# Starting the first expert layer three slots earlier, in turn 5 instead of turn 6, beside the graph-attention turns

## The chip, the cores and the metric

The kernel runs on one core of one Trainium2 chip. The metric is the device time of one launch in microseconds. The engines are PE (TensorE), DVE (VectorE), ACT (ScalarE), POOL (GpSimd, which issues the indirect scatters) and SP (SyncE, which issues the plain loads and stores).

## The reference

`x` is 128 graphs of 64 tokens with 128 features, float32. Four residual blocks follow each other; each works on the layer norm of `x`.

```
x = x + gat(layernorm(x), adj)              # attention over each graph's neighbours, elu
x = x + moe0(layernorm(x))                  # 8 experts, hidden 512, relu, top 2 of 8
x = x + ggnn(layernorm(x), adj)             # 3 rounds of aggregation and a GRU cell
x = x + moe1(layernorm(x))                  # 16 experts, hidden 256, silu gate, top 2 of 16
```

The change lies in the first two blocks. In `moe0` each token is scored against 8 experts, its best two are picked, and `out = sum over the two of prob * (W2[e] @ relu(W1[e] @ t + b1[e]) + b2[e])`.

## The kernel before

**Tiles.** The 8192 tokens are 16 groups of 512 (four tiles of 128). One stage, `gat_and_experts`, does the attention block, the routing of `moe0` and its experts in one software pipeline of turns. Turn T does the attention of group T, the second layer norm and the turn-in of group T − 1, and the routing of group T − 2: `route` scores its tokens and picks experts, `place` turns the picks into row numbers (`slots`). GpSimd's `send_rows(T - 2)` then scatters the group's rows into `queue0`, a buffer in DRAM with one region for each expert: eight indirect scatters for a group, in segment 1 of turn T.

**Slots.** The experts' work is cut into 68 slots. Slots 0 to 55 are doubles: 256 queued rows of one expert. Slots 56 to 67 are pairs of single tiles of 128 rows. A slot p passes three steps in three segments that follow each other: TensorE transposes its rows (`a_ps_x<-ident,xq`, L1503), then does its up step (L1516, L1521 for singles), then its down step (L1532). VectorE copies the row numbers (`a_ids`, L1132) and the expert's up weights behind the transposes, and adds the bias to the result (`a_y`, L1161, L1165 for singles); GpSimd sends each slot's result to `result0` with two indirect scatters (L1006).

**Turns and segments.** A turn has four segments j = 0 to 3, and a segment carries one slot: `p = FOUR * T + j - FIRST_SLOT`. With `FIRST_SLOT = 24`, slot 0 is in segment 0 of turn 6. Turns below `EARLY` have no slots and use their own, shorter order of work. The order on every engine is written out by hand, and each engine works in order: what stands behind a waiting instruction waits too. On TensorE a segment does the transposes of slot p, the up step of p − 1 and the down step of p − 2, in this order, with the pieces of the attention between the segments. In segment 1 on VectorE `begin(now)` for the slot stands ahead of `place(two_back)`. On GpSimd, in segment 1:

```
if at_down:
    send_results(at_down)
if j == 1 and group(T - 2) is not None:
    send_rows(T - 2)
```

**Tables.** Which rows and which expert a slot takes is only known at run time. VectorE makes a table for four double slots at a time (`doubles_1`, `doubles_2`, `doubles_3`), batch b = T − 4 in turn T. SP's loop over the slots waits, ahead of slot 4b, for that table and for group b + 2 to have landed in `queue0`, then loads the slots' rows into `xq` (L968; four buffers, so a load also waits until the slot four places back has been begun):

```
if slot.double and p % FOUR == 0:
    batch = p // FOUR
    sp.wait_ge(tables.made, batch + 1)
    for s in range(0 if batch == 0 else batch + 2, batch + 3):
        wait_landed(sp, c, s % TURN, s // TURN + 1)
```

The tables of the single slots are made in turn 18 (`T == NG + 2`), and SP writes padding rows into the queue after slot 55's load. Behind this stage come the GRU stage and the second expert layer, which the change doesn't touch.

Of the kernel before, what the change touches and what calls it, by code (L numbers as in the profile page):

```python
# [29 lines left out]
FOUR = 4  # L30
DOUBLES = 56
SINGLES = 24
FIRST_SLOT = 24
EARLY = 6
OUT_BUFFERS = 8
NEG = -float(1 << 55)
EPS = 1e-5
# [19 lines left out]
def wait(eng, steps, name, s):  # L57

    if type(s) is int and s < 0:
        return  # L60
    eng.wait_ge(steps.sem, steps.upto(name, s))
# [735 lines left out]
def gat_and_experts(nc, c, x, adj, gat_w, gat_wT, gat_a2, gate_w, gate_b, weights, small_weights, up_b, down_b):  # L797
# [4 lines left out]
    with ExitStack() as ctx:  # L802
# [17 lines left out]
        pairs = DOUBLES + SINGLES // PAIR  # L820
        turns = -(-(pairs + 2 + FIRST_SLOT) // FOUR)
        tables = TokenTables(nc, ctx, c, E0)
# [46 lines left out]
        def scores_at(s):  # L869
            return ps_y[:, 0:G * E0] if s + 2 < EARLY else ps_o[:, 0, 0:G * E0]  # L870

        def ranks_at(s):
            return ps_y[:, G * E0:G * E0 + (G + 1) * E0] if s + 2 < EARLY else ps_o[:, 1, 0:(G + 1) * E0]

# [36 lines left out]
        def group(s):  # L911
            return s if 0 <= s < NG else None

        def slot_of(p):
            return Slot(p) if 0 <= p < pairs else None

        def stages(T, j):

            p = FOUR * T + j - FIRST_SLOT
            return slot_of(p), slot_of(p - 1), slot_of(p - 2)  # L920
# [98 lines left out]
        def _(v):  # L1019
# [19 lines left out]
            def stats(m, V, s):  # L1039
                for t in range(G):  # L1040
                    last = v.bn_stats(m.stats[:, t, :], c.x[:, s * G + t, :])
                last.then_inc(V.sem, 1)

            def aggregate(m, V, s):
                wait(v, V, "stats", s)
                alone(v, c)
                for t in range(G):
                    last = v.bn_aggr(m.mv[:, t, :], m.stats[:, t, :])
                last.then_inc(V.sem, 1)

            def shift(m, V, A, s):
                wait(v, A, "rstd", s)
                v.scalar_tensor_tensor(out=m.shift[:], in0=m.mv[:, :, 0], scalar=-1.0, in1=m.rstd[:],
                                       op0=ALU.mult, op1=ALU.mult).then_inc(V.sem, 1)

            def stats_1(s):
                v.wait_ge(arrived[s % TURN], 32 * (s // TURN + 1))
                alone(v, c)
                stats(norm1, VN1, s)

            def mask(s):
                wait(v, QX, "s", s - 2)
                v.tensor_scalar(neg[s % 2][:], adj_sb[:, s * G:(s + 1) * G, :], 0.0, NEG, ALU.is_le,
                                ALU.mult).then_inc(VM.sem, 1)

            def attend(s):
                wait(v, AE, "e", s)
                v.scalar_tensor_tensor(out=e[:], in0=e[:], scalar=0.2, in1=e[:], op0=ALU.mult,
                                       op1=ALU.max).then_inc(VA.sem, 1)
                wait(v, VA, "lrelu", s)  # L1070
                v.tensor_reduce(rowmax[:], e[:], AX.X, ALU.max).then_inc(VA.sem, 1)
                wait(v, VA, "max", s)
                v.tensor_tensor(e[:], e[:], bc(rowmax[:], N), ALU.subtract).then_inc(VA.sem, 1)
# [8 lines left out]
            def update(s):  # L1082
                xs = c.x[:, s * G:(s + 1) * G, :]
                wait(v, VU, "z", s)
                v.scalar_tensor_tensor(out=xz[:], in0=z[:], scalar=-1.0, in1=xs, op0=ALU.max, op1=ALU.add).then_inc(VU.sem, 1)
                wait(v, VU, "xz", s)
                wait(v, AZ, "elu", s)
                v.scalar_tensor_tensor(out=xs, in0=elu[:], scalar=1.0, in1=xz[:], op0=ALU.min, op1=ALU.add).then_inc(VU.sem, 1)
# [91 lines left out]
            for T in range(turns):  # L1180
                g, before_g, two_back, next_g = group(T), group(T - 1), group(T - 2), group(T + 1)
                batch = T - 4
                if T < EARLY:
                    stats_1(next_g)
                    aggregate(norm1, VN1, next_g)
                    if before_g is not None:
                        update(before_g)
                    shift(norm1, VN1, AN1, next_g)
                    if before_g is not None:
                        wait(v, VU, "x1", before_g)  # L1190
                        stats(norm2, VN2, before_g)
                        aggregate(norm2, VN2, before_g)
                    mask(next_g)
                    attend(g)
                    if before_g is not None:
                        shift(norm2, VN2, AN2, before_g)
                    if two_back is not None:
                        route(two_back)
                    mixed(g)
                    if two_back is not None:  # L1200
                        place(two_back)
                    if batch >= 0:
                        wait(v, VK, "carried", batch + 2)
                        tables.doubles_1(v, c)
                        tables.doubles_2(v, c)
                        tables.doubles_3(v, c, batch)
                    continue
                now, at_up, at_down = stages(T, 0)
                if two_back is not None:
                    route(two_back)  # L1210
                if now:
                    begin(now)
                rest(at_up, at_down)
                if before_g is not None:
                    update(before_g)
                if T == NG + 2:
                    tables.singles_1(v, c)

                now, at_up, at_down = stages(T, 1)
                if g is not None:  # L1220
                    attend(g)
                if now:
                    begin(now)
                if two_back is not None:
                    place(two_back)
                rest(at_up, at_down)
                if before_g is not None:
                    stats(norm2, VN2, before_g)
                    aggregate(norm2, VN2, before_g)
                if 0 <= batch < tables.batches:  # L1230
                    wait(v, VK, "carried", batch + 2)
                    tables.doubles_1(v, c)
                if T == NG + 2:
                    tables.singles_2(v, c)

                now, at_up, at_down = stages(T, 2)
                if before_g is not None:
                    shift(norm2, VN2, AN2, before_g)
                if now:
                    begin(now)  # L1240
                if next_g is not None:
                    stats_1(next_g)
                    aggregate(norm1, VN1, next_g)
                rest(at_up, at_down)
                if next_g is not None:
                    mask(next_g)
                if T == NG + 2:
                    tables.singles_3(v, c)
                if 0 <= batch < tables.batches:
                    tables.doubles_2(v, c)  # L1250

                now, at_up, at_down = stages(T, 3)
                if next_g is not None:
                    shift(norm1, VN1, AN1, next_g)
                if g is not None:
                    mixed(g)
                if now:
                    begin(now)
                if 0 <= batch < tables.batches:
                    tables.doubles_3(v, c, batch)  # L1260
                rest(at_up, at_down)
                if T == NG + 2:
                    tables.real_tiles(v, c)
                    v.wait_ge(c.prob_step, 1)
                    v.tensor_scalar(c.den[:], c.gap[:], 1.0, None, ALU.add)
                    v.drain()
                    v.reciprocal(c.prob[:, 0, :], c.den[:])
                    v.drain()
                    v.tensor_tensor(c.prob[:, 1, :], c.gap[:], c.prob[:, 0, :], ALU.mult)

        @block.scalar
        def _(act):
# [84 lines left out]
            for T in range(turns):  # L1357
                g, before_g, next_g = group(T), group(T - 1), group(T + 1)
                if T < EARLY:
                    copy_turned("x", g, xnT)  # L1360
# [69 lines left out]
        def _(pe):  # L1430
# [12 lines left out]
            def score_rows(s):  # L1443
                pe.wait_ge(turned_out, turn_of["r", s] + 1)
                if s + 2 < EARLY:
                    wait(pe, VK, "carried", s - 1)
# [8 lines left out]
            def project(s):  # L1455
# [12 lines left out]
                wait(pe, VU, "z", s - 1)  # L1468
                if s >= EARLY:
                    wait(pe, VS, "scores", s - 2)  # L1470
# [1015 lines left out]
```

## Time and profile before

| | |
|---|---|
| median of three runs | 1067.07 us (1066.52 to 1067.55) |
| profiled execution, its own time | 1067.07 us |
| its span in the trace | 1065.3 us |
| mean granted TensorE clock | 0.936 |
| TensorE busy with matmuls | 950.3 us, 89% of the span |
| VectorE, ScalarE, GpSimd busy | 766.1, 553.1, 592.7 us |

Times in the rows count from the start of the span. The granted clock is a share of 2.4 GHz, so 0.50 is 1.2 GHz. "[idle before <-releaser]" is how long the engine had been idle ahead of the instruction and what ended it.

### The profile page before, as it was taken

Reading aid. Unit: us, or ns where it says so; the run is one execution under the profiler, and the core shown is the slowest. Engines: PE = TensorE matmul, PEld = TensorE weight load, DVE = VectorE, ACT = ScalarE, POOL = GpSimd, SP = SyncE. Lnnn points to the kernel's source line nnn. Section 1 sums busy time; section 2 is a strip of 40 time slices with the busy share of each in tenths; the row PEclk is TensorE's granted clock in tenths of the full one; section 3 lists DMA queues with packets and bytes.
Section 4 is the critical chain, followed back from the end, with each engine's and each line's share of the span. In section 5 each row is a group of like instructions: output and inputs, shape, how many; then the busy total and the mean of one; then the engine's idle time right before and its main releaser. Section 6 shows DMA issues by size and latency. Waiting matters only on the chain. (4 is left out here: it accounts for less than half of the span.)

```text
span 1065.3 us, 24158 instructions
## 1 busy us (share of the span) xinstructions
PE 950.3 (89%) x6368; PEld 771.2 (72%) x6369; DVE 766.1 (72%) x2968; ACT 553.1 (52%) x1356; POOL 592.7 (56%) x625
## 2 busy tenths in 40 slices
PE   4676999999999996699999999999966899999970
PEld 3566999999989996355555555556535899999970
DVE  5567888888876663478898988989775555555558
ACT  4655665665553342355565655666524344444455
POOL 2155677777777754101355555555536777666670
PEclk9776999999999998699999999999986999999995
DMA  9611422222222422202303133040012643333349
GB/s 225 223 39 60 101 79 81 76 79 73 81 81 74 123 66 85 80 4 77 92 23 106 37 92 104 26 131 26 31 37 66 137 125 94 94 89 92 89 167 363
DMA packets 101512, 99.36 MB, mean 93 GB/s; under 512 B 32412, under 2 KB 86300, under 8 KB 101148
## 3 DMA queue, kind: packets, MB, share of 16 engines
q1 hardware_dynamic: 84252, 62.83, 21.3%
q0 software_dynamic: 17152, 35.29, 9.5%
q8 instruction: 44, 0.72, 0.3%
q14 instruction: 64, 0.52, 0.2%
HBM read 55.44 MB, written 42.62 MB: 92 GB/s over the span
## 5 line engine op out<-in xcount | busy, mean ns | idle before, releaser
L431 POOL DMA_INDIRECT queue<-rows,slots x256 | 260.4, 1017 | 161.5 <-issue 68.7
L2216 POOL DMA_INDIRECT result<-e_y,e_ids x144 | 144.0, 1000 | 57.2 <-issue 46.7
L1006 POOL DMA_INDIRECT result<-a_y,a_ids x136 | 134.4, 988 | 61.8 <-issue 37.2
L2247 PE MATMUL e_ps_h<-e_xT,e_up_of 128*128 128x128 f32 x1152 | 143.1, 278 | 3.0 <-DVE e_hT L2360 2.9
L2247 PEld LDWEIGHTS e_ps_h<-e_xT,e_up_of 128*128 128x128 f32 x1152 | 136.7, 195 | 3.7 <-issue 3.1
L1532 PEld LDWEIGHTS a_ps_y<-w_sb,a_hT 128*128 128x128 f32 x1088 | 131.2, 192 | 4.1 <-issue 1.3
L1532 PE MATMUL a_ps_y<-w_sb,a_hT 128*128 x1088 | 132.6, 275 | 1.1 <-DVE a_y L1165 1.1
L1516 PE MATMUL a_ps_up<-a_xT,a_up_of 128*128 128x256 f32 x448 | 106.7, 381 | 0.0
L2360 DVE TENSOR_TENSOR e_hT<-e_ps_h,e_gate 128x512 f32<-128x512 f32 x72 | 49.7, 690 | 73.6 <-ACT e_gate L2295 73.5
L2295 ACT ACTIVATE e_gate<-e_ps_h 128x512 f32<-128x512 f32 x72 | 43.0, 597 | 96.9 <-PE e_ps_h L2247 96.9
L1516 PEld LDWEIGHTS a_ps_up<-a_xT,a_up_of 128*128 128x128 f32 x448 | 80.7, 190 | 10.1
L1890 ACT ACTIVATE g_rg<-g_ps_r,g_bsum 128x512 f32<-128x512 f32 x48 | 32.9, 685 | 94.6 <-PE g_ps_n L1789 94.6
L284 POOL TENSOR_TENSOR g_head_rstd<-g_head_vare,half_neg 128x4 f32<-128x4 f32 x16 | 16.8, 1050 | 111.4 <-DVE g_head_vare L277 111.4
L1351 ACT ACTIVATE a_hT<-a_ps_up,b_sb 128x256 f32<-128x256 f32 (+1 forms) x160 | 60.2, 435 | 34.3 <-PE a_ps_up L1516 22.6
L2262 PE MATMUL e_ps_y<-w_sb,e_hT 128*128 x576 | 76.3, 276 | 0.0
L2262 PEld LDWEIGHTS e_ps_y<-w_sb,e_hT 128*128 128x128 f32 x576 | 70.4, 193 | 0.2 <-issue 0.2
L2317 DVE COPY e_up_of<-w_sb 128x512 f32 x144 | 60.1, 457 | 1.6 <-issue 0.6
L1146 DVE TENSOR_SCALAR a_hT<-a_ps_up,b_sb 128x256 f32<-128x256 f32 x112 | 49.0, 478 | 7.9 <-PE a_ps_up L1516 7.2
L1343 ACT ACTIVATE a_xT<-a_ps_x 128x256 f32<-128x256 f32 x68 | 25.8, 379 | 54.8 <-PE a_ps_x L1503 54.8
L1979 DVE SCALAR_TENSOR_TENSOR g_cand<-g_ps_hn,b_hh_sb,g_rg 128x512 f32<-128x512 f32 x48 | 35.8, 745 | 21.2 <-ACT g_rg L1890 21.0
L1782 PE MATMUL g_ps_r<-g_state,w_hh_sb 128*128 128x512 f32 x96 | 50.3, 606 | 0.0
L1783 PE MATMUL g_ps_z<-g_state,w_hh_sb 128*128 128x512 f32 x96 | 49.4, 596 | 0.0
(280 smaller groups left out, 2074.5 us busy)
## 6 DMA issues: line engine op xcount, KB each, us to landing
xq<-queue SPq DMA_DIRECT2D x168, 64.5 KB
g_y<-result SPq DMA_DIRECT2D x20, 512.0 KB, 4.1
xq<-queue SPq DMA_DIRECT2D x56, 129.0 KB
x_res<-x SPq DMA_DIRECT2D x16, 256.0 KB, 3.8
w_sb<-w SPq DMA_DIRECT2D x2, 2048.0 KB, 12.8
queue<-rows,slots POOLq DMA_INDIRECT x256, 2.4
w_sb<-w SPq DMA_DIRECT2D x16, 256.0 KB, 4.0
rows<-result SPq DMA_DIRECT2D x8, 512.0 KB, 7.9
```

Of the source, the lines that this page charges most:

```text
L431: pool.indirect_dma_start(out=queue, out_offset=bass.IndirectOffsetOnAxis(ap=c.slots[q][:, k, t:t + 1], axis=0), in_=c.rows[q][:, k, t, :] ...
L1006: pool.indirect_dma_start(out=c.result0, out_offset=bass.IndirectOffsetOnAxis(ap=ids[slot.k][:, t, :].bitcast(U32), axis=0), in_=y[slot.k] ...
L1351: last = act.activation(hT[slot.b][:, q * size:(q + 1) * size], ps_up[0][:, q * size:(q + 1) * size], ACT.Relu, bias=up_b[:, bass.ds(exper ...
L1516: last = pe.matmul(ps_up[half][:, q * DOUBLE:(q + 1) * DOUBLE], up_of[b][:, (2 * half + q) * P:(2 * half + q + 1) * P], xT[b][:], start=Tr ...
L1532: last = pe.matmul(ps_y[:, t * D:(t + 1) * D], hT[at_down.b][:, first:first + P], down[:, bass.ds(expert_of(at_down, t) * wide + q * P, P) ...
L1782: pe.matmul(ps_r[:], c.w_hh[:, 0:D], h[:], start=True, stop=False)
L1783: pe.matmul(ps_z[:], c.w_hh[:, D:2 * D], h[:], start=True, stop=False)
L2216: pool.indirect_dma_start(out=result, out_offset=bass.IndirectOffsetOnAxis(ap=ids[at_down.k][:, t, :].bitcast(U32), axis=0), in_=y[at_down ...
L2247: last = pe.matmul(ps_h[b][:, t, q * P:(q + 1) * P], up_of[at_up.k % 4][:, t, q * P:(q + 1) * P], xT[at_up.k % 4][:, t, :], start=True, st ...
L2262: last = pe.matmul(ps_y[b][:, t * D:(t + 1) * D], hT[at_down.k % 4][:, t, q * P:(q + 1) * P], down[:, bass.ds(e * (chunks * P) + q * P, P) ...
L2317: last = v.tensor_copy(up_of[now.k % 4][:, t, :], up[:, bass.ds(expert_of(0, t) * wide, wide)])
L2360: v.tensor_tensor(hT[at_up.k % 4][:], ps_h[at_up.k % 2][:, :, H1:2 * H1], gate[at_up.k % 4][:], ALU.mult).then_inc(hT_vec, 1)
```

## The change

Slot 0 moves from segment 0 of turn 6 to segment 1 of turn 5, and every slot with it: three segments earlier against the attention turns. Turn 5 becomes a mixed turn (`EARLY = 5`), so turn 4 is the only early turn that makes a table, batch 0. Batch 1's table is made in the mixed branch of turn 5. The number of unrolled turns falls from 24 to 23.

```
-FIRST_SLOT = 24
-EARLY = 6
+FIRST_SLOT = 21
+EARLY = 5
...
                     if two_back is not None:
                         place(two_back)
-                    if batch >= 0:
+                    if batch == 0:
                         wait(v, VK, "carried", batch + 2)
                         tables.doubles_1(v, c)
                         tables.doubles_2(v, c)
```

`EARLY` also picks which PSUM tile holds the scores and ranks of a group (`s + 2 < EARLY` takes `ps_y`, else `ps_o`), so group 3's move to `ps_o`, and with them two waits on TensorE that guard it.

## Rows read from the trace of the kernel before

**Rows 1.** The page: 40 slices of the span, busy tenths of TensorE, its granted clock.

```profile
PE   4676999999999996699999999999966899999970
...
PEclk9776999999999998699999999999986999999995
```

**Rows 2.** Windows: length, busy us (x count) of PE, PEld, DVE, ACT, POOL, clock, DMA share, GB/s.

```profile
112.96:287.09 174.13, 174.13 (x1402) 162.71 (x1401) 145.33 (x691) 103.45 (x271) 128.79 (x132) 1.00 0.24 76
287.09:351.05 63.96, 62.76 (x448) 58.32 (x445) 47.26 (x211) 27.66 (x70) 48.45 (x50) 1.00 0.27 84
```

**Rows 3.** Waits of SP's queue, 60 to 430 us: us in total, times, longest.

```profile
SPq L418 <- DMA queue<-rows,slots: 159.5, 32, 42.0
```

**Rows 4.** Timeline, TensorE: transposes of slots 1, 5, 9, 12, 37, 49, 52.

```profile
100.06 0.42 PE L1503 MATMUL a_ps_x<-ident,xq 128*128 128x128 f32 x2
...
120.54 0.42 PE L1503 MATMUL a_ps_x<-ident,xq 128*128 128x128 f32 x2
...
141.31 0.42 PE L1503 MATMUL a_ps_x<-ident,xq 128*128 128x128 f32 x2
...
155.75 0.42 PE L1503 MATMUL a_ps_x<-ident,xq 128*128 128x128 f32 x2
...
287.09 0.42 PE L1503 MATMUL a_ps_x<-ident,xq 128*128 128x128 f32 x2
...
339.86 0.38 PE L1503 MATMUL a_ps_x<-ident,xq 128*128 128x128 f32 x2
...
351.05 0.38 PE L1503 MATMUL a_ps_x<-ident,xq 128*128 128x128 f32 x2
```

**Rows 5.** Timeline, SP: loads of slots 0 to 3, 12, 16, 44, 52.

```profile
88.98 2.37 SPq L968 DMA_DIRECT2D xq<-queue  x4
...
140.97 0.33 SPq L968 DMA_DIRECT2D xq<-queue  x1
...
160.97 0.33 SPq L968 DMA_DIRECT2D xq<-queue  x1
...
306.90 0.33 SPq L968 DMA_DIRECT2D xq<-queue  x1
...
347.65 0.33 SPq L968 DMA_DIRECT2D xq<-queue  x1
```

**Rows 6.** DMA issues: KB each, median us from issue to landing.

```profile
a_w<-gat_w SPq DMA_DIRECT2D x1, 64.0 KB, 2.0
```

**Rows 7.** Timeline, TensorE: the first transposes of turns 6 and 7.

```profile
92.64 1.09 PE L1440 MATMUL a_ps_t<-ident,a_xn 128*128 128x128 f32 x4 [0.66 <-ACT a_rT L1308]
...
112.96 0.60 PE L1440 MATMUL a_ps_t<-ident,a_xn 128*128 128x128 f32 x4
```

**Rows 8.** TensorE's clock: timeline rows behind holes, then windows (columns of rows 2).

```profile
30.39 0.66 PE L1440 MATMUL a_ps_t<-ident,a_pbd 128*128 128x128 f32 x4 [1.92 <-ACT a_pbd L1331]
...
69.91 1.11 PE L1440 MATMUL a_ps_t<-ident,a_pbd 128*128 128x128 f32 x4 [3.70 <-ACT a_pbd L1331]
...
103.68 0.66 PE L1440 MATMUL a_ps_t<-ident,a_pbd 128*128 128x128 f32 x4 [1.48 <-ACT a_pbd L1331]
...
70.00:75.00 5.00, 5.00 (x24) 5.00 (x25) 2.22 (x19) 2.73 (x6) 2.87 (x3) 0.50 0.16 53
...
83.00:99.00 16.00, 11.88 (x68) 10.92 (x69) 9.56 (x64) 7.73 (x19) 7.10 (x9) 0.50 0.23 67
```

**Rows 9.** Timeline, turn 8: TensorE's up step, VectorE's bias and table.

```profile
141.57 1.89 PE L1516 MATMUL a_ps_up<-a_xT,a_up_of 128*128 128x256 f32 x8
...
145.39 0.43 DVE L1161 TENSOR_TENSOR a_y<-a_ps_y,b_sb 128x256 f32<-128x256 f32 x1 [0.89 <-PE a_ps_y L1532]
...
154.59 0.21 DVE L721 SCALAR_TENSOR_TENSOR tt_rows<-tt_row,tt_base,step_double 1x4 int32<-1x4 f32 x1
```

**Rows 10.** Timeline, GpSimd, turn 8: the first and the last of ten scatters.

```profile
146.59 0.96 POOL L1006 DMA_INDIRECT result<-a_y,a_ids  x1 [0.58 <-issue]
...
157.97 0.96 POOL L431 DMA_INDIRECT queue<-rows,slots  x1 [0.30 <-issue]
```

## The prediction, made before the changed kernel was seen

> **What bounds the kernel now.** I read the page's slices first: TensorE is busy nine tenths or more in slices 5 to 15 of 40 (107 to 400 us), at full clock, and has holes and a lower clock before them [rows 1]. The change touches the stage that ends near 420 us, so the rest of the page is left aside. Then the windows: from the start of turn 7 to that of slot 37, 112.96 to 287.09 us, TensorE is busy 174.13 of 174.13 us at granted clock 1.00 (2.4 GHz), and from there to slot 52 it is busy 62.76 of 63.96 us [rows 2]. So TensorE sets the pace of the mixed turns, and anything hidden behind it today costs nothing until it comes late. What is late next? The queue's own waits show it: SP waits 159.5 us, 32 times, for rows that the scatters write into queue0 [rows 3]. These waits do no harm today because SP asks well ahead of TensorE. How far ahead is the quantity that the change spends, and I took it from the start times of the slots' first transposes and of their loads.
>
> **How far ahead a load is today.** Slot 4b is the first that needs table b and the scattered rows of group b+2. That group is placed in segment 1 of turn b+4; the slot is in segment 0 of turn b+6 before, and in segment 1 of turn b+5 after. Take b = 3. Group 5's rows land and SP issues slot 12's load at 140.97; TensorE transposes slot 12 at 155.75 [rows 4, 5]. That is 14.78 us ahead. The slot moved to the earlier place would be wanted where slot 9 is now, at 141.31 [rows 4]: the cover shrinks by 14.44 to 0.34 us, and the load's own latency no longer fits into it.
>
> **The change part by part.**
>
> *Three slots earlier, at the end.* The 68 slots end three places sooner relative to the turns. From slot 49 to slot 52 TensorE takes 339.86 to 351.05, 11.19 us [rows 4]. That is the whole gain, and a later turn holding the same work can't add to it. One turn fewer is unrolled; the slots and their instructions are the same in number.
>
> *Turn 5 becomes a mixed turn.* Slot 0 stands in it at segment 1, ahead of that turn's second transposes, its mix and everything behind. Slot 0's load can't move: SP issues it at 88.98, when group 2's scatters (issued in turn 4, which stays as it is) have landed [rows 5]. Latency of such a load, L: it is not paired with its landing in the trace. The upper bound is slot 52: issued 347.65, transposed 351.05 with TensorE never idle, so at most 3.4 us [rows 4, 5]. Below, the nearest row is a 64 KB load with 2.0 us from issue to landing [rows 6]. I take 2.4, nearer to the lower end, because the load is twice as large but goes into a queue that has just been idle. By the Trainium skill, page DMA: Bandwidth & Descriptors, section Anatomy of one DMA, a DMA has a fixed cost of about 2 us plus its bytes at 436 GB/s; as an estimate that is 2.3 us here, and the sum would be 1 us shorter by it.
>
> So slot 0 begins at 88.98 + 2.4 = 91.4, and TensorE, in order, stands before it with the turn's first transposes, projection and ranks done. What is left of turn 5 (two up steps, one down step, three turns of GAT work) is today's stretch from slot 1 at 100.06 to turn 7's start at 112.96, 12.9 us, less one up and one down step, 3.8 us (141.57 to 145.39): 9.1 us at full clock [rows 4, 7, 9]. It would be 18.2 us at half clock, which TensorE has after a long idle stretch: 0.50 from 83 to 99 us today [rows 8]. I take 15.6 (some waits on ScalarE, most of it at half clock), which puts turn 6 at 107.0 instead of 92.64 [rows 7]. From a turn's start to its segment-1 slot is 120.54 − 112.96 = 7.6 us [rows 4, 7], so slot 4 begins at 114.6. Bounds: 100.5 + 7.6 = 108.1 and 109.6 + 7.6 = 117.2; slot 4's own load would allow 108.7.
>
> *The loop that closes in every turn after it.* Follow turn 8 today. The segment-1 slot's transposes start at 141.31; behind them TensorE does an up and a down step, and VectorE writes y at 145.39. GpSimd has that slot's two result scatters ahead of the group's eight row scatters, starts at 146.59, and issues ten at 1.26 us apart; the last starts at 157.97. SP issues the next table's first load at 160.97 [rows 4, 5, 9, 10]. Sum 19.66 us. Over turns 7 to 15, nine pairs, this distance is 19.6 to 21.4 with mean 20.0; the first is 120.54 to 140.97, the last 287.09 to 306.90 [rows 4, 5]. The table itself is ready at 154.59, before the rows, so it is not what is late [rows 9]. Today the load starts slot 4b of a turn and a half later and no loop exists. After the change the load belongs to the segment-1 slot of the very next turn, and that slot stands in front of the steps that release the next scatters. The period of a turn is then at least 20.0 + 2.4 = 22.4 us, against TensorE's 20.8 (141.31 − 120.54 [rows 4]). GpSimd's sixteen scatters, 16 × 1.26 = 20.2 us, fit into it, so it adds no backlog.
>
> The loop runs from slot 4 (turn 6) to slot 52 (turn 18): twelve turns. Nine of them cost 1.6 us more than today; the last three, where the GAT work thins out and today's pace is 17.6 us (52.77 for three, slots 37 to 49 [rows 4]), cost 4.8 each. Slot 52 begins at 114.6 + 12 × 22.4 = 383.4, against 351.05 [rows 4]: +32.4 us. The three slots gained are inside this difference.
>
> *Clock.* A wait of 1.6 us between full stretches: the nearest row is 1.48 us at 103.68, and the four transposes behind it take 0.66 us, as at full clock, not 1.11 [rows 8]. The three long waits are 4.8 us each, and after 3.70 us at 69.91 the clock is 0.50 from 70 to 75 us [rows 8]. So I charge the up and the down step behind the transposes of slots 44 and 48, inside the loop, at half clock (2 × 3.8 us more) and about 8 us of half clock behind slot 52, 4 us: together 11.6; bounds 0 and 14. Behind slot 52 TensorE runs back to back to the end today; pads, singles and their tables keep their distances.
>
> *The other edits with one answer.* `batch == 0` in place of `batch >= 0` only says that turn 4 is the one early turn with a table; batch 1's table moves into the mixed branch, 3 us of VectorE behind slots that wait anyway: 0, and still 0 if uncovered, since rows, not tables, are late. The change of which PSUM tile holds scores and ranks in turn 5 is 0 to 1 us either way, under the wait for slot 0.
>
> **Sum.** 32.4 + 11.6 = 44.0 on the profiled execution's span of 1065.3, whose own time is 1067.07, also the median of the three runs: **1111 us**. Everything behind this stage shifts whole.
>
> **Rivals.**
>
> *No waits (same time).* If the loads arrive in time, slot 52 stands twelve of today's turns behind 114.6: 219.3 for eleven (120.54 to 339.86) and 20.8 for one give 354.7, 3.7 later than today, and with turn 6 at 104 it is no change: 1067 to 1070. It decides at a load issued 18.4 us after the previous segment-1 slot; the shortest seen is 19.6 [rows 4, 5].
>
> *Faster.* Turn 5 absorbs its three slots for less than they save: turn 6 would have to begin before 92.64 + 11.19 − 2.1 = 101.7 with none of the twelve waits. At 100.5 the time is 1067 + 7.9 − 11.2 = 1064. For it speaks that turn 5's TensorE is idle; against it that the idle time lies ahead of slot 0's load, not behind it, and the loop.
>
> *The clock falls in every turn.* Each wait of 1.5 us would send TensorE to half rate; up and down steps then take 3.8 us more inside the loop: 26.2 × 12 + 114.6 = 429, +78, and 4 behind: 1149. The hole of 1.48 us speaks against it. For it speaks the second slice of the page, where the clock averages 0.7 and a hole of 1.92 us stands at 30.39, though among other holes [rows 1, 8]. The Trainium skill, page TensorE: Matmul & The Clock Gate, section HAM oscillation, describes this pattern: a wait for data in each pass of a loop makes each next pass begin at the low rate. The holes of 3.70 us here agree, the hole of 1.48 does not.
>
> **How the numbers follow.** Main case 0.80 (its own range: low 108.7 + 12 × 21.6 = 367.9, +17, no clock loss, 1084; high 117.2 + 12 × 23.4, with L at 3.4, = 398, +47, clock 14, 1128); clock in every turn 0.09; no waits 0.06; faster 0.04; something else 0.01. The range for 8 in 10 is the main case's, 1084 to 1128. About 0.2%, 2.1 us, is what a measurement can tell from no change: faster 0.04, same 0.05, slower 0.91.
>
> **What would show it.** In the changed kernel's trace: slot 0's transposes near 91.4 after a long idle stretch of TensorE; turn 6 near 107; from then on one wait of TensorE a turn, at the segment-1 slot, 1 to 2 us long, released by the load of xq, and turns of about 22.4 us; three waits of about 5 us ahead of slots 44, 48 and 52, the clock at 0.5 behind them; SP's wait for the rows followed at once by the load that TensorE stands for. The prediction is wrong if TensorE is busy through the turns as today, if the period is far from 22.4, or if the clock drops between 120 and 330 us.

## The result, and the profile after

The changed kernel takes **1094.37 us** (median of 4 runs, 1092.74 to 1095.02), the kernel before 1066.95 us in the same comparison: ratio 1.0254, 95% interval 1.0236 to 1.0272, so 27.4 us slower. Its profiled execution took 1093.53 us, with a span of 1091.8.

The page of the changed kernel, the rows that answer to [rows 1], and the group of the slots' first transposes, which has idle time that DMA ended:

```profile
span 1091.8 us, 24159 instructions
...
PE   3667999999988899399999999999984999999970
...
PEclk9667999999998899689999999999995999999995
...
L1503 PE MATMUL a_ps_x<-ident,xq 128*128 128x128 f32 x136 | 27.9, 288 | 31.9 <-DMA xq<-queue 31.9
```

Windows of the changed kernel, as [rows 2]: from slot 4 to slot 40 (turns 6 to 15), from there to slot 52, and on to slot 67:

```profile
108.29:305.96 197.67, 188.87 (x1500) 175.64 (x1496) 159.23 (x750) 113.06 (x297) 139.98 (x144) 1.00 0.23 73
305.96:375.12 69.16, 55.43 (x364) 50.29 (x364) 39.84 (x183) 23.99 (x61) 47.01 (x49) 0.93 0.22 70
375.12:433.77 58.65, 58.65 (x470) 57.11 (x471) 36.76 (x130) 21.34 (x65) 30.50 (x31) 0.96 0.26 77
```

Where [rows 2] had TensorE idle for 0 and 1.2 us, it is now idle 8.8 us in nine turns and 13.7 us in the last three. Who ends the idle time is in the waits of TensorE, and SP's wait for the rows, [rows 3], has grown from 159.5 to 303.0 us:

```profile
PE a_ps_x L1503 <- DMA xq<-queue: 31.9, 13, 10.6
```

```profile
SPq L418 <- DMA queue<-rows,slots: 303.0, 31, 39.6
```

Thirteen waits: slot 0's, and one in each turn from 7 to 18, each ahead of the first slot of a table. Their places in the timeline, with slots 0, 4, 8, 12, 40, 44, 48, 52 and the last slot, 67 (as [rows 4]):

```profile
88.25 0.69 PE L1503 MATMUL a_ps_x<-ident,xq 128*128 128x128 f32 x2 [10.61 <-DMA xq<-queue]
...
108.29 0.42 PE L1503 MATMUL a_ps_x<-ident,xq 128*128 128x128 f32 x2
...
130.56 0.44 PE L1503 MATMUL a_ps_x<-ident,xq 128*128 128x128 f32 x2 [1.32 <-DMA xq<-queue]
...
152.67 0.44 PE L1503 MATMUL a_ps_x<-ident,xq 128*128 128x128 f32 x2 [1.05 <-DMA xq<-queue]
...
305.96 0.44 PE L1503 MATMUL a_ps_x<-ident,xq 128*128 128x128 f32 x2 [1.17 <-DMA xq<-queue]
...
327.67 0.44 PE L1503 MATMUL a_ps_x<-ident,xq 128*128 128x128 f32 x2 [3.65 <-DMA xq<-queue]
...
351.40 0.44 PE L1503 MATMUL a_ps_x<-ident,xq 128*128 128x128 f32 x2 [3.98 <-DMA xq<-queue]
...
375.12 0.69 PE L1503 MATMUL a_ps_x<-ident,xq 128*128 128x128 f32 x2 [4.96 <-DMA xq<-queue]
...
433.77 0.38 PE L1503 MATMUL a_ps_x<-ident,xq 128*128 128x128 f32 x2
```

The difference of 26.1 us at slot 67 (433.77 against 407.63 before) is made of four parts. Turn 6's segment-1 slot stands at 108.29 against 100.06 [rows 4]: +8.2. Three slots are saved: −11.2. The twelve turns from there to turn 18's segment-1 slot take 266.8 us against 239.8 before (100.06 to 339.86 [rows 4]): +27.0. The slots behind slot 52 take 58.65 instead of 56.58: +2.1. The +8.2 hides some of what turn 5 costs, since turn 5 began 3.5 us earlier in this execution (72.58 against 76.08 us), ahead of anything that the change touches. Counted from its start, slot 4 stands 35.7 us behind it, against 24.0 for slot 1 before: +11.7, a little more than the three slots save. So by these traces turn 5 and the slots saved come out near even, and the loss is made in the twelve turns.

One turn of the loop, in the timelines of VectorE, GpSimd and SP, answers to [rows 5, 9, 10]; it begins with the transposes at 152.67:

```profile
156.76 0.42 DVE L1161 TENSOR_TENSOR a_y<-a_ps_y,b_sb 128x256 f32<-128x256 f32 x1 [0.89 <-PE a_ps_y L1532]
```

```profile
157.96 0.96 POOL L1006 DMA_INDIRECT result<-a_y,a_ids  x1 [1.70 <-DVE a_y L1161]
...
169.51 0.96 POOL L431 DMA_INDIRECT queue<-rows,slots  x1 [0.30 <-issue]
```

```profile
172.52 0.33 SPq L968 DMA_DIRECT2D xq<-queue  x1
```

The next segment-1 slot starts at 174.68. So the turn took 22.01 us: 4.1 to the bias, 1.2 to GpSimd's first scatter, 11.6 over ten scatters' starts, 3.0 until SP may load, 2.2 for the load. The eight periods from slot 8 to slot 40 are 21.7 to 22.1 us.

### The profile page after: what moved, and what is told of

It is laid out like the page before. It is cut to its first block and busy times, and to the rows that moved or that the text cites. A ratio compares the mean times of both kernels' runs of the same rounds, so it can differ in the third digit from the quotient of the medians.

```text
span 1091.8 us, 24159 instructions
## 1 busy us (share of the span) xinstructions
PE 952.1 (87%) x6368; PEld 769.5 (70%) x6369; DVE 767.5 (70%) x2968; ACT 552.2 (51%) x1356; POOL 594.7 (54%) x625
## 5 line engine op out<-in xcount | busy, mean ns | idle before, releaser
L1516 PE MATMUL a_ps_up<-a_xT,a_up_of 128*128 128x256 f32 x448 | 113.3, 398 | 0.0
L1516 PEld LDWEIGHTS a_ps_up<-a_xT,a_up_of 128*128 128x128 f32 x448 | 84.7, 199 | 11.7 <-issue 0.2
L1503 PE MATMUL a_ps_x<-ident,xq 128*128 128x128 f32 x136 | 27.9, 288 | 31.9 <-DMA xq<-queue 31.9
L1146 DVE TENSOR_SCALAR a_hT<-a_ps_up,b_sb 128x256 f32<-128x256 f32 x112 | 48.9, 478 | 8.9 <-PE a_ps_up L1516 7.9
```

The costliest lines, as they stand in the source:

```text
L1146: last = v.tensor_scalar(hT[slot.b][:, (2 + q) * DOUBLE:(3 + q) * DOUBLE], ps_up[1][:, q * DOUBLE:(q + 1) * DOUBLE], up_b[:, bass.ds(exper ...
L1516: last = pe.matmul(ps_up[half][:, q * DOUBLE:(q + 1) * DOUBLE], up_of[b][:, (2 * half + q) * P:(2 * half + q + 1) * P], xT[b][:], start=Tr ...
```

## The experiments

Five of them try the loop by moving the scatters, three by moving the slots. The median of before in the same comparison is 1066.36 us for `rows_first`, `first22`, `first23` and `first24`, and 1066.79 us for the other four.

**Rows ahead of results.** `rows_first` changes the order of GpSimd's work in the changed kernel:

```
-if at_down:
-    send_results(at_down)
 if j == 1 and group(T - 2) is not None:
     send_rows(T - 2)
+if at_down:
+    send_results(at_down)
```

> The changed kernel, in which GpSimd sends the eight row scatters of segment 1 ahead of the two result scatters of that segment instead of behind them. Loop theory: the rows no longer wait for a result that TensorE makes behind the awaited slot's transposes. They start about 3 us behind those transposes instead of 7.8, so a turn of the loop takes 22.0 - 4.8 = 17.2 us, below TensorE's 20.8, and the waits of about 1 us a turn vanish up to turn 15; in turns 16 to 18 little or nothing is left. Slot 52 begins near 108.3 + 240 = 348 and the time is 1064 to 1068. Rival, turn 5: the loss is made by the turn that now holds three slots, and the wait of 10.6 us in it; then nothing changes much, 1090 to 1095. Rival, GpSimd is short of time: sixteen scatters a turn at 1.26 us are 20.2 us in either order; then 1090 to 1095 too.

Measured: 1074.44 us, ratio to before 1.0069 (1.0051 to 1.0086), so 20 us below the changed kernel. Slots 4, 8, 12 and 52 in its timeline of TensorE, and what GpSimd and SP do between slots 8 and 12:

```profile
112.65 0.42 PE L1503 MATMUL a_ps_x<-ident,xq 128*128 128x128 f32 x2
...
133.56 0.42 PE L1503 MATMUL a_ps_x<-ident,xq 128*128 128x128 f32 x2
...
154.38 0.42 PE L1503 MATMUL a_ps_x<-ident,xq 128*128 128x128 f32 x2
...
358.85 0.44 PE L1503 MATMUL a_ps_x<-ident,xq 128*128 128x128 f32 x2 [1.33 <-DMA xq<-queue]
```

```profile
136.73 0.96 POOL L431 DMA_INDIRECT queue<-rows,slots  x1 [0.67 <-issue]
...
145.58 0.96 POOL L431 DMA_INDIRECT queue<-rows,slots  x1 [0.30 <-issue]
```

```profile
148.56 0.91 SPq L968 DMA_DIRECT2D xq<-queue  x2
```

The rows start 3.2 us behind the transposes, the load is issued at 148.56, 5.8 us ahead of its use, and the turn takes 20.82. The waits of turns 7 to 16 are gone, as the loop theory asks, and the twelve turns from slot 4 to slot 52 take 246.2 us (112.65 to 358.85), 20.6 less than in the changed kernel. The loop itself is still there, since VectorE places the rows behind its work for the awaited slot, but its way around is 15.0 us to the load (133.56 to 148.56) and 2.2 for the load, so shorter than a turn. The waits that stay are three:

```profile
PE a_ps_x L1503 <- DMA xq<-queue: 12.4, 3, 8.5
```

The expected 1064 to 1068 was missed by 6 us. It put slot 52 near 348, and slot 52 stands at 358.85. Of the difference 4.4 us lie ahead of the loop: the expected time started from slot 4 at 108.3, where it stands in the changed kernel's profiled execution, and here it stands at 112.65. The turns ahead of slot 0 have the same code and yet end 4.0 us apart (turn 5 begins at 72.58 in the one and 76.61 in the other). The other 6.5 us lie in the twelve turns: 3.9 are the waits of 2.58 and 1.33 us ahead of slots 48 and 52, and 1.7 the up step behind the first of them, which ran in part at half clock. The wait of 8.51 us ahead of slot 0 is the changed kernel's own (10.61 there).

**Rows still later.** `rows_later` sends them in segment 2, behind its results:

```
-    if j == 1 and group(T - 2) is not None:
+    if j == 2 and group(T - 2) is not None:
```

> The changed kernel, in which GpSimd sends a group's eight row scatters in segment 2, behind that segment's two result scatters, instead of in segment 1. Loop theory: the rows now wait for a result made some 4.4 us later and lose that much a turn. The loop takes 22.0 + 4.4 = 26.4 us a turn, twelve turns: about 53 us more than the changed kernel, 1147, and TensorE waits some 5 us in every turn, long enough to lose its clock (3.7 us was, in the changed kernel), which puts 1 to 4 us more into each turn: 1147 to 1190. Rival, turn 5 or the time that GpSimd needs for its sixteen scatters: neither is touched, 1090 to 1098.

Measured: 1185.90 us, ratio 1.1113 (1.1089 to 1.1137). Slots 8 and 12 in the timeline, and the waits:

```profile
140.12 0.69 PE L1503 MATMUL a_ps_x<-ident,xq 128*128 128x128 f32 x2 [7.19 <-DMA xq<-queue]
...
170.15 0.69 PE L1503 MATMUL a_ps_x<-ident,xq 128*128 128x128 f32 x2 [7.06 <-DMA xq<-queue]
```

```profile
PE a_ps_x L1503 <- DMA xq<-queue: 100.1, 13, 10.7
```

The first such turn takes 30.0 us (140.12 to 170.15), and the eight from slot 8 to slot 40 take 30.5 in the mean. Two things are added to the 22.0 us of the changed kernel. The first is the later result. In the changed kernel VectorE's bias of segment 1 starts 4.1 us behind the awaited transposes at 152.67, and that of segment 2 10.0 us:

```profile
162.66 0.41 DVE L1161 TENSOR_TENSOR a_y<-a_ps_y,b_sb 128x256 f32<-128x256 f32 x1
```

That is 5.9 us, where 4.4 were expected. The second is the clock. Each wait of some 7 us leaves TensorE at half clock for the transposes (0.69 us, not 0.42) and the up step (3.60 us, not 1.89); the down step behind it runs at full clock again here, and in part at half clock in later turns. So the next segment's transposes come 6.1 us behind the awaited ones and not 4.2, and in later turns up to 7.0. That is 1.9 us in the first turn and 2.4 in the mean, so 0.2 us of a turn are left unexplained:

```profile
140.60 3.60 PE L1516 MATMUL a_ps_up<-a_xT,a_up_of 128*128 128x256 f32 x8
144.01 1.97 PE L1532 MATMUL a_ps_y<-w_sb,a_hT 128*128 x16
...
152.08 0.42 DVE L1161 TENSOR_TENSOR a_y<-a_ps_y,b_sb 128x256 f32<-128x256 f32 x1
```

The total fell into the expected range, though the later result cost more than expected. This is the rival of the prediction in which the clock falls in every turn, brought about by a longer wait, at 2.4 us a turn and not the 3.8 that the rival took. That the same GpSimd work in three orders gives 1074, 1094 and 1186 us rules out that the number of scatters by itself made the loss.

**The control.** `before_rows_first` is the first edit made in the kernel before, where the loads have some 12 us of cover.

> The kernel before with the row scatters of segment 1 ahead of its result scatters: the control. Loop theory: before the change the load has 12 us of cover, so rows that land 5 us earlier change nothing: within 0.2% of before. Rival, the order of the scatters is worth something by itself: 3 us or more faster, and then the gain of the same swap in the changed kernel isn't the loop's.

Measured: 1067.84 us, ratio 1.0012 (1.0002 to 1.0021), 1 us slower if anything. The swap is worth 20 us where the slots stand in the loop and nothing here.

**The last turns.** `rows_first_held` adds this to `rows_first`:

```
 if at_down:
-    send_results(at_down)
+    held.append(at_down)
+if (T, j) not in ((15, 3), (16, 0), (16, 3), (17, 0)):
+    while held:
+        send_results(held.pop(0))
```

> The changed kernel with the row scatters ahead of the result scatters, and besides with the result scatters of segment 3 of turns 15 and 16 and of segment 0 of turns 16 and 17 held back until the rows of the next segment 1 are sent. Theory: in the last turns TensorE's pace (17.6 us) is below the 20.2 us of sixteen scatters, GpSimd falls behind, and the rows stand in its queue behind older results; sent past them they are 5 us earlier, the waits of 2.6 and 1.3 us in turns 17 and 18 vanish and the time is 3 to 5 us below that of the kernel with the rows first, 1069 to 1072. Rival, these waits come from the load or the scatters' landing: no change, 1074.

Measured: 1071.83 us, ratio 1.0051 (1.0032 to 1.0069), whose interval overlaps that of `rows_first`; by time alone it is not settled. The trace (this kernel's L1507 is L1503 of the others) shows the wait ahead of slot 48 gone and that ahead of slot 52 grown:

```profile
334.01 0.44 PE L1507 MATMUL a_ps_x<-ident,xq 128*128 128x128 f32 x2 [0.19 <-DMA xq<-queue]
...
354.23 0.44 PE L1507 MATMUL a_ps_x<-ident,xq 128*128 128x128 f32 x2 [3.13 <-DMA xq<-queue]
```

In both orders GpSimd has eight row and eight result scatters from turn 16's rows to turn 17's, and they take 20.2 us in both (324.66 to 344.86 with the rows first, 319.79 to 340.03 here). Turns that TensorE alone would do in 17.6 us can't go faster than that: the wait could be put off for a turn, not removed.

**Fewer slots in turn 5.** The changed kernel with `FIRST_SLOT` at 22, 23 and 24, all with `EARLY = 5`:

```
-FIRST_SLOT = 21
+FIRST_SLOT = 22    # and 23, and 24
```

> The changed kernel with slot 0 in segment 2 of turn 5 (FIRST_SLOT 22), so two slots earlier than before, not three. Loop theory: the awaited slot stands about 4.2 us later against the scatters than in the changed kernel, and the scatters no longer stand behind it in the same turn but behind the slot ahead of it; the load is issued some 2 us before it must be. No waits in turns 7 to 15, perhaps 1 to 3 us each in turns 16 to 18. Time: 2 x 3.7 us saved, less a stretch of turn 5 of about 5 us: 1063 to 1069. Rival, turn 5: two thirds of the loss remain, about 1085.

> The changed kernel with slot 0 in segment 3 of turn 5 (FIRST_SLOT 23), one slot earlier than before. Loop theory: no loop waits, slot 0's load lands about when segment 3 comes: one slot saved, 3.7 us, less up to 3 us of turn 5: 1063 to 1067. Rival, turn 5: a third of the loss remains, about 1076.

> Half of the change alone: turn 5 is a mixed turn (EARLY 5, batch 1's table in the mixed branch), but slot 0 stays in segment 0 of turn 6 as before (FIRST_SLOT 24). Loop theory: the order of turn 5 costs or gains 0 to 2 us, 1065 to 1069. Rival, the reordered turn 5 is what costs: well above 1070.

Measured: 1073.86 us, ratio 1.0071 (1.0057 to 1.0085) with slot 0 in segment 2; 1068.24 us, 1.0022 (1.0007 to 1.0036) in segment 3; 1064.60 us, 0.9981 (0.9967 to 0.9995) with no slot in turn 5. The waits for loads in the first two:

```profile
PE a_ps_x L1503 <- DMA xq<-queue: 10.6, 3, 6.3
```

```profile
PE a_ps_x L1503 <- DMA xq<-queue: 5.1, 2, 2.9
```

With the slot one segment later than in the changed kernel the waits of turns 7 to 15 are gone: the 20.5 us between 1094.37 and 1073.86 are a step, where 24 to 23 and 23 to 22 cost 3.6 and 5.6 us. The loop closes only in segment 1, where the awaited slot stands ahead of the results that stand ahead of the rows. That `first22` was expected at 1063 to 1069 is a miss; `first23` came 1 us above its range. Turns 5 and 6 together tell part of why. From turn 5's first transposes to turn 7's they take 34.1 us with no slot in turn 5 (76.08 to 110.19), 40.7 with one, 43.4 with two and 48.9 in the changed kernel (72.58 to 121.49): 6.6, 9.3 and 14.8 us more, for 3.7, 7.5 and 11.2 us saved at the end. The net of 2.9 us is most of the 3.6 that `first23` loses against `first24`. For `first22` it is only 1.8 of 9.3 us. Its waits ahead of slots 48 and 52 add 4.3 (2.94 and 1.33), and the up step behind the first of them, in part at half clock, 1.7; where the rest lies was not looked for. Slots put in turn 5 don't fill its idle time, since most of that lies ahead of slot 0's load. Whether slot 0 could be loaded sooner was not tried.

**The best one.** `first24_rows_first` joins the mixed turn 5 without slots and the swap:

> The mixed turn 5 without slots in it (EARLY 5, FIRST_SLOT 24), with the rows ahead of the results. Theory: no loop here either, so the same as without the swap, 1063 to 1066, a little below the kernel before.

Measured: 1064.32 us, ratio 0.9982 (0.9970 to 0.9993), the same as `first24`. Both are about 2 us below the kernel before, at the edge of what can be told; where their 2 us come from was not tried. Turns 5 and 6 take 34.1 us in `first24` against 36.9 before (76.08 to 112.96), and the granted clock in turn 6 is 0.91 where it was 0.82 (the second line is the kernel before):

```profile
91.65:110.19 18.54, 17.06 (x127) 15.25 (x127) 14.91 (x78) 12.10 (x33) 12.15 (x13) 0.91 0.46 124
92.64:112.96 20.32, 18.84 (x126) 17.02 (x127) 17.52 (x95) 12.22 (x33) 14.79 (x16) 0.82 0.42 95
```

## Why the prediction was right, and which terms were off

**Way and mechanism.** Forecast 1111, range 1084 to 1128, slower at 0.91; measured 1094.4. The loop is there, one wait a turn at the segment-1 slot, released by the load of xq. The two moves of the scatters that shorten it below TensorE's pace and lengthen it move the time by −20 and +92 us. The state of the rival "no waits" is shown for turns 7 to 16 by `rows_first`, and there the time is 1074, not 1067 to 1070. The size was forecast less well: 44 us of loss against 27. Every term that was off was too high, so none made up for another.

**The load's latency.** 2.4 us from bounds of 2.0 and 3.4; 172.52 to 174.68 is 2.2. The Trainium skill (DMA: Bandwidth & Descriptors, Anatomy of one DMA) states a fixed cost and a cost for the bytes, fitted to transfers that GpSimd issues; worked out from them, the prediction's estimate was 2.3. The trace agrees within 0.1 us, for a load that SP issues.

**The period.** 22.4 forecast, 22.0 measured in turns 7 to 15; in the turn of the timelines the chain to SP's load was 19.85 rather than the mean of 20.0, and the load's latency 2.2 rather than 2.4.

**Turn 5.** Slot 0 was put at 91.4 and came at 88.25; its wait of 10.61 us is the long idle stretch that was named. Of the 3.1 us, 3.0 lie ahead of the change: SP issued that load at 86.00 instead of 88.98, since turn 5 began 3.5 us earlier in this execution. No term of the prediction is answered by that. The rest of turn 5 took 12.5 us and not 15.6, as the clock came back sooner than taken: it was 0.50 up to 94.5 us and 1.00 from 97. So turn 6 stood at 100.71, not 107.0, and slot 4 at 108.29, not 114.6, just below the bound of 108.7 that its own load was to set:

```profile
91.50:94.50 3.00, 3.00 (x10) 2.47 (x9) 2.17 (x14) 1.86 (x6) 2.19 (x3) 0.50 0.11 32
97.00:100.71 3.71, 3.71 (x28) 3.50 (x27) 3.33 (x17) 3.53 (x10) 2.80 (x4) 1.00 0.16 53
```

```profile
100.71 0.60 PE L1440 MATMUL a_ps_t<-ident,a_xn 128*128 128x128 f32 x4
```

**The clock in the last turns** is the step that was mis-sized most, 11.6 us against 5.5. It charged 2 × 3.8 us inside the loop and 4 behind slot 52. The waits were near the forecast (3.65, 3.98 and 4.96 us against 4.8 each), and the clock did fall, but for some 3 us behind the first two. The windows of the changed kernel show it:

```profile
324.00:328.00 4.00, 0.35 (x4) 0.33 (x4) 1.72 (x3) 0.00 (x0) 3.30 (x3) 1.00 0.38 115
328.00:331.00 3.00, 3.00 (x9) 2.38 (x9) 1.44 (x6) 1.22 (x3) 2.18 (x3) 0.51 0.44 135
332.00:336.00 4.00, 4.00 (x31) 3.79 (x30) 2.70 (x15) 0.78 (x3) 1.04 (x2) 1.00 0.04 16
352.00:355.00 3.00, 3.00 (x9) 2.38 (x8) 1.09 (x6) 1.10 (x3) 1.98 (x3) 0.50 0.32 110
```

Only the up step ran slow, 1.7 us more in each of two turns (periods of 23.73 and 23.72 against 22.0). Behind slot 52 the stage lost 2.1 us and not 4. The first fall, at 328 us, lies inside the 120 to 330 us in which the prediction said that a falling clock would prove it wrong. It stands behind the wait ahead of slot 44, which the prediction's own sums place near 338.6 and which came at 327.67; from slot 4 to slot 40, in turns 6 to 15, the clock was 1.00.

**Sum.** 44.0 forecast. Less 3.1 for slot 0, 3.1 for the rest of turn 5, 9.6 for the twelve turns (266.8 against 268.8 + 7.6; 5.4 of them are the period and 4.2 the clock) and 1.9 behind slot 52 leaves 26.3; measured are 26.1 at slot 67 and 26.5 in the spans.

**The waits of 1 us.** TensorE stayed at full clock behind holes of 0.6 to 1.3 us in turns 7 to 15, as the hole of 1.48 us in [rows 8] had said. In `rows_later`, with holes of 6.9 to 8.6 us, it was at half clock behind the awaited load in each of turns 7 to 18. That agrees with the pattern that the Trainium skill (TensorE: Matmul & The Clock Gate, HAM oscillation) describes.

**What was left out.** The prediction had GpSimd's sixteen scatters as no limit. That holds for the period of 22 us. With the rows first, where the way around the loop is shorter than a turn, it is one in turns 15 to 17.

## What to carry to other kernels

When a stage is moved earlier in a software pipeline, subtract the distance moved from the cover of each load it needs; where less than the load's latency is left, look at what stands behind the waiting instruction on its engine. If the work that releases the next load stands there, the wait is not paid once but in every turn, and the period is the sum around the loop. The order of two sends on an engine far from the bottleneck can then be worth more than the move itself.

## What the runs showed of the hardware

The granted clock came back at different distances from a wait. Behind waits of 3.65 and 3.98 us TensorE was at half clock for some 3 us, behind the one of 4.96 us for some 4. A window from the latter:

```profile
376.00:379.00 3.00, 3.00 (x8) 2.36 (x7) 0.44 (x2) 1.07 (x3) 1.93 (x2) 0.50 0.41 130
```

And turn 5, ahead of which no kernel here changes the order of work on TensorE, began at 72.58 us in the changed kernel's profiled execution and between 74.77 and 76.62 in the others, while the kernel before itself ran from 1062.7 to 1068.5 us over 23 runs of one comparison. A difference of 2 us between two traces of this kernel can't be put down to an edit by the trace alone.
